# Order of one chunk's attention passes: products and folds between the links of the maximum chain, both weighings behind it

**Profile.** One profiled execution on the slowest core, in us unless ns is written; L12 is line 12 of the kernel. 1 busy time (PEld: TensorE's weight loads), 2 busy tenths in 40 slices (PEclk: granted clock), 3 DMA queues, 4 the chain that ended last, 5 costly groups with the idle time before them and its releaser, 6 DMA issues. The chain is left out here.

```text
span 6791.8 us, 56800 instructions
## 1 busy us (share of the span) xinstructions
PE 3634.3 (54%) x14811; PEld 2821.0 (42%) x14811; DVE 3299.9 (49%) x6546; ACT 1409.7 (21%) x3123; POOL 3389.9 (50%) x3358
## 2 busy tenths in 40 slices
PE   1373266661100455553667776686666649764442
PEld 1263155550000444442445554574554539333331
DVE  7594344443100345556667776436677761222225
ACT  0000122211100111111344443333444423210000
POOL 4787766667888355552145553004554500036772
PEclk9655676765655577766888888897888879887675
DMA  1142144341100233333355554115555530233333
GB/s 38 25 102 43 36 116 118 115 98 16 32 2 2 73 93 95 93 93 67 122 156 166 173 163 112 55 47 160 160 167 160 161 85 0 115 119 93 93 93 52
DMA packets 289801, 630.58 MB, mean 93 GB/s; under 512 B 79692, under 2 KB 134320, under 8 KB 286384
## 3 DMA queue, kind: packets, MB, share of 16 engines
q0 software_dynamic: 168256, 437.11, 25.2%
q1 hardware_dynamic: 121328, 190.89, 8.7%
HBM read 560.35 MB, written 66.48 MB: 92 GB/s over the span
## 5 line engine op out<-in xcount | busy, mean ns | idle before, releaser
L875 PE MATMUL edge_sums<-edge_rows,edge_hot 128*128 128x272 f32 (+3 forms) x4640 | 1498.5, 485 | 928.5 <-issue 219.9
L809 POOL DMA_INDIRECT edge_rows<-kv_rows,dst_index x928 | 879.8, 948 | 1462.5 <-POOLq L89 667.2
L875 PEld LDWEIGHTS edge_sums<-edge_rows,edge_hot 128*128 128x128 f32 x4640 | 1093.4, 244 | 1231.9 <-issue 420.7
L809 POOL DMA_INDIRECT edge_rows<-rel_rows,dst_other_index x464 | 464.4, 1001 | 750.9 <-ACTq L89 559.1
L809 POOL DMA_INDIRECT edge_rows<-xl_rows,dst_index x464 | 454.9, 980 | 462.9 <-PE edge_sums L875 260.5
L1116 PE MATMUL edge_own_rows<-dst_x,edge_hot_t 128*128 x1856 | 595.8, 479 | 139.8 <-DVE edge_rows L949 88.3
L809 POOL DMA_INDIRECT edge_rows<-rows,src_index x464 | 456.2, 983 | 225.9 <-issue 131.2
L1116 PEld LDWEIGHTS edge_own_rows<-dst_x,edge_hot_t 128*128 128x128 f32 x1856 | 436.3, 245 | 270.7 <-issue 192.5
L1032 DVE TENSOR_TENSOR edge_rows<-edge_rows,edge_turn_p 128x2048 f32<-128x2048 f32 x174 | 396.6, 2280 | 186.1 <-ACT edge_rows L1195 185.7
L211 POOL DMA_INDIRECT table_dst<-proj_dst_put_stage x350 | 418.1, 1195 | 97.8 <-issue 86.2
L885 DVE TENSOR_TENSOR l_acc<-l_acc,edge_sums 128x258 f32 (+1 forms) x464 | 198.0, 427 | 436.4 <-PE edge_sums L875 183.6
(11 more groups left out here) (391 smaller groups left out, 5661.3 us busy)
## 6 DMA issues: line engine op xcount, KB each, us to landing
edge_where<-local_dst SPq DMA_DIRECT2D x174, 256.0 KB
dst_rank_keys<-in_dst SPq DMA_DIRECT2D x85, 312.5 KB
rel_rows<-proj_out SPq DMA_DIRECT2D x25, 1024.0 KB, 3.8
edge_where<-local_src SPq DMA_DIRECT2D x58, 256.0 KB
edge_rows<-kv_rows,dst_index POOLq DMA_INDIRECT x928
kv_rows<-proj_out SPq DMA_DIRECT2D x50, 260.0 KB, 2.0
edge_rows<-rows,src_index POOLq DMA_INDIRECT x464
edge_rows<-xl_rows,dst_index POOLq DMA_INDIRECT x464
```

The costliest lines, as they stand in the source:

```text
L809: pool.indirect_dma_start(out=self.rows[:, h * U + b, 0:self.width], out_offset=None, in_=self.source[:, :], in_offset=bass.IndirectOffset ...
L875: last = nc.tensor.matmul(sums[p % len(sums)][:, 0:width], self.hot[s % 2][:, 2 * (p % 4) + i, :], self.half(s)[:, 2 * (p % 4) + i, first: ...
```

**Old kernel.**

- median of three runs: 6776.8 us
- the profiled execution's own time: 6793.74 us
- its span: 6791.8 us
- PE, PEld (matmuls, weight loads) busy: 54%, 42%
- DVE (VectorE) busy: 49%
- ACT (ScalarE) busy: 21%
- POOL (GpSimd) busy: 50%
- mean granted clock of TensorE: 0.736 of full speed

**Task.**

```python
q = (xn @ wq[l] + bq[l]).reshape(n, H, DH)
k = (xn @ wk[l] + bk[l]).reshape(n, H, DH)
v = (xn @ wv[l] + bv[l]).reshape(n, H, DH)
scores = jnp.einsum('ehd,ehd->eh', q[dst], k[src]) * scale
m = jax.ops.segment_max(scores, dst, num_segments=n)
ex = jnp.exp(scores - m[dst])
z = jax.ops.segment_sum(ex, dst, num_segments=n)
attn = ex / z[dst]
agg = jax.ops.segment_sum(attn[:, :, None] * v[src], dst, num_segments=n)
h = h + agg.reshape(n, TD) @ wo[l] + bo[l]
```

**Change tried.** The loop over the steps is split in two. The order for sums stays as it was. For products VectorE's order in a step becomes: product 0, `runs`, product 1, fold 0, `links` and `face`, adds 4 and 5, product 2, `form` and `lower`, adds 6 and 7, product 3, fold 1, weighing 0, `fix`, weighing 1, adds 0 to 3. Before, it was product 0, `runs`, adds 4 and 5, `links` and `face`, adds 6 and 7, `form` and `lower`, product 1, fold 0, product 2, weighing 0, product 3, fold 1, weighing 1, `fix`, adds 0 to 3. TensorE's order follows: the pairs of chunk d are issued as two, one and one about `send`, `expand` of the third batch and `spread`, and `expand` of the fourth batch stands ahead of `scale` and `turn_back`.

```diff
--- before.py
+++ after.py
@@ -1043,10 +1043,44 @@
             def add(p, n):
                 add_to_node(nc, dve, acc, n, sums, width, p, summed, stored)
 
-            for f in range(CHUNKS + 2):
+            def step_dot(f):
                 c, d = f - 1, f - 2
-                if chunk(f) and dot:
+                if chunk(f):
                     multiply(4 * f)
+                if chunk(c):
+                    runs(c)
+                if chunk(f):
+                    multiply(4 * f + 1)
+                    fold(2 * f)
+                if chunk(c):
+                    links(c)
+                    face(c)
+                if chunk(d):
+                    tiles = e.node_tiles(nc, dve, 2 * d + 1)
+                    add(8 * d + 4, tiles[0])
+                    add(8 * d + 5, tiles[1])
+                if chunk(f):
+                    multiply(4 * f + 2)
+                if chunk(c):
+                    form(c)
+                    lower(c)
+                if chunk(d):
+                    add(8 * d + 6, tiles[2])
+                    add(8 * d + 7, tiles[3])
+                if chunk(f):
+                    multiply(4 * f + 3)
+                    fold(2 * f + 1)
+                if chunk(c):
+                    weigh(2 * c)
+                    tiles = e.node_tiles(nc, dve, 2 * c)
+                    fix(c, tiles[0])
+                    weigh(2 * c + 1)
+                    dve.wait_ge(fixed, c + 1)
+                    for n in range(4):
+                        add(8 * c + n, tiles[n])
+
+            def step_sum(f):
+                c, d = f - 1, f - 2
                 if chunk(c):
                     runs(c)
                 if chunk(d):
@@ -1062,30 +1096,15 @@
                 if chunk(c):
                     form(c)
                     lower(c)
-
                 if chunk(f):
-                    if dot:
-                        multiply(4 * f + 1)
-                        fold(2 * f)
-                    else:
-                        total(2 * f)
-                if chunk(c) and not dot:
+                    total(2 * f)
+                if chunk(c):
                     e.mark(nc, dve, 2 * c, summed)
-
-                if chunk(f) and dot:
-                    multiply(4 * f + 2)
-                if chunk(c):
                     weigh(2 * c)
-                    if not dot:
-                        e.mark(nc, dve, 2 * c + 1, summed)
-
+                    e.mark(nc, dve, 2 * c + 1, summed)
                 if chunk(f):
-                    if dot:
-                        multiply(4 * f + 3)
-                        fold(2 * f + 1)
-                    else:
-                        total(2 * f + 1)
-                        bend(f)
+                    total(2 * f + 1)
+                    bend(f)
                 if chunk(c):
                     weigh(2 * c + 1)
                     tiles = e.node_tiles(nc, dve, 2 * c)
@@ -1093,6 +1112,12 @@
                     dve.wait_ge(fixed, c + 1)
                     for n in range(4):
                         add(8 * c + n, tiles[n])
+
+            for f in range(CHUNKS + 2):
+                if dot:
+                    step_dot(f)
+                else:
+                    step_sum(f)
 
         @block.tensor
         def _(pe):
@@ -1153,8 +1178,35 @@
                 for n in numbers:
                     e.add_pair(nc, pe, 4 * s + n, sums, stored, summed, first, width)
 
-            expand(0)
-            for f in range(CHUNKS + 2):
+            def step_dot(f):
+                c, d = f - 1, f - 2
+                if chunk(c):
+                    turn_scores(c)
+                if chunk(f):
+                    expand(4 * f + 1)
+                if chunk(d):
+                    pairs(2 * d + 1, (0, 1))
+                if chunk(c):
+                    send(c)
+                if chunk(d):
+                    pairs(2 * d + 1, (2,))
+                if chunk(f):
+                    expand(4 * f + 2)
+                if chunk(c):
+                    spread(c)
+                if chunk(d):
+                    pairs(2 * d + 1, (3,))
+                if chunk(f):
+                    expand(4 * f + 3)
+                if chunk(c):
+                    scale(c)
+                    turn_back(c)
+                if chunk(f):
+                    expand(4 * f + 4)
+                if chunk(c):
+                    pairs(2 * c, (0, 1, 2, 3))
+
+            def step_sum(f):
                 c, d = f - 1, f - 2
                 if chunk(c):
                     turn_scores(c)
@@ -1168,20 +1220,23 @@
                     spread(c)
                 if chunk(d):
                     pairs(2 * d + 1, (2, 3))
-
                 if chunk(f):
                     expand(4 * f + 2)
                 if chunk(c):
                     scale(c)
                     turn_back(c)
-
                 if chunk(f):
                     expand(4 * f + 3)
-
-                if chunk(f):
                     expand(4 * f + 4)
                 if chunk(c):
                     pairs(2 * c, (0, 1, 2, 3))
+
+            expand(0)
+            for f in range(CHUNKS + 2):
+                if dot:
+                    step_dot(f)
+                else:
+                    step_sum(f)
 
         @block.scalar
         def _(act):
```

**Predicted.** DVE and PE taking turns was taken to bound the chunk. About 26 us a chunk, 2.8 less, over 58 chunks gives 160 us, taken as 155: 6,622 us, range 6,540 to 6,740.

**After the run.** New time over old: 1.0075, so slower.

The changed kernel takes 6833.1 us (median of eight runs, 6828.35 to 6838.4), the kernel before 6784.2 in the same series: ratio 1.0075, interval 1.0064 to 1.0086. It is slower by 0.75%, where 2.3% faster was forecast. The profiled execution has a span of 6832.2 us.

What follows compares the result with a forecast made beforehand.

Steps and rivals of the forecast that it cites:

- What bounds a chunk: In both product passes: no engine is full; the order in which DVE and PE take turns bounds the chunk.
- the three idle times: DVE idling before three adds, said to lie in one chunk between first and second product: 1.08, 2.53 and 1.29 us.
- What the order is worth: Both product passes: transfers to PE and back run under products and a fold; about 26 us a chunk, 2.8 less.
- the walk: Reading through the new order of a chunk: 21 us DVE work, about 1 wait, some 3 of gaps, about 24.8 us.
- the wait of 1 us forecast ahead of the second product: In each chunk of the new order, DVE waits about 1 us for the second product's operands.
- DVE waits about 1 us for the second product's operands and little at the links: All the DVE waits listed for a chunk of the new order, besides some 3 us of gaps.
- still fits: POOL starts a gather every 1.25 us, 20 us for a chunk's 16, which fits, though released closer to their use.
- The downside named: Third and fourth batch's gathers land after DVE wants them; with low clock 30 us a chunk, 6,850 us; slower 0.08.
- a lower clock at the late pairs: First two pairs slow: costs about 2 us before the last adds and next turn, gives about 1 back.
- some 4 us of idling ahead of these pairs: PE idles some 4 us before the first half's pairs, which wait for a weighing behind the last fold; clock falls.

**Why the prediction was wrong.**

**The main cause.** VectorE's third product of a chunk (keys times queries for its third batch of four tiles) waits for TensorE's third `expand`, the matmuls that spread the queries to the edges of the third batch. The signal of that `expand` (the raising of the semaphore that VectorE waits for) comes about 8 us after its matmuls have run: at 3844.11 us for matmuls that ended at 3836.4 in one chunk, and 7.9 us late in the median. In these passes TensorE's signals are held back while GpSimd issues a long row of gathers without a pause, and most come together about 3 us after the row's last gather has started. The new order makes that row twelve gathers long in nearly every chunk, and asks for the `expand` before it is over. With one wait added on GpSimd that cut the row to eight, the same order took 6602.6 us in place of 6833.1. With no gathers in the two product passes it took 6502.4 us, and every signal of TensorE came within 0.02 us of its work.

**What bounds a chunk: right.** The forecast said that no engine is full and that the taking of turns between VectorE and TensorE sets the time. VectorE's work is 21 us of a chunk before and after. One reading under it was loose: the three idle times that it added to 4.9 us come from two chunks, and the 1.08 us stands ahead of the last add before a first product, not between the first product and the second; 3.8 us lie there.

**What the order is worth: right, for a kernel without gathers.** Hiding the transfers of the maximum chain under products and folds was to take 28.8 us a chunk to about 26. With the gathers of the product passes left out of both kernels, the new order was faster by the same 2.8 us a chunk (23.55 against 26.35; 6502.4 against 6651.0 us, one run each). Only the difference agrees: both chunks are some 2.4 us shorter than the walk's. And it agrees in part by luck, since the wait of 1 us forecast ahead of the second product is in neither trace of the new order (at most 0.3 us in 610). In the real kernel too the waits ahead of the adds shrank, from 130.7 to 40.1 us in 610 us of a pass.

**The step that failed: "DVE waits about 1 us for the second product's operands and little at the links".** That list of waits has nothing ahead of the third product. The walk took a matmul's end in the records for the moment at which others may go on, and beside gathers it is not. The missing term is the late signal: 5.9 us of waiting ahead of the third product in a chunk (122.0 us in 610). By the runs with and without gathers, they cost the old order 2.4 us a chunk and the new one 6.0. The loss of 3.6 is more than the 2.8 gained. The chunk grew by 0.75 us, which over 58 chunks is some 44 us; the kernel is 49 us slower.

**GpSimd "still fits": true as busy time, and beside the point.** Sixteen gathers at 1.25 us are 20 us, and they do fit. What counted was how they stand in a row. With both weighings behind the last fold the first half's pairs come later, and the gathers that they release start only 3.1 us before product 0, where it was 5.3 (a gather at 3827.17 for a product at 3830.26; before, 3807.76 for 3813.06). Three batches are then issued without a pause. With the first weighing alone put back before the last fold the kernel took 6541.1 us: its gathers went out eight in a row, and no such wait was left.

**The downside named was the wrong one with nearly the right size.** The forecast's way to slower was that rows released late land after VectorE wants them, at 30 us a chunk. A chunk did take 29.5 us. But the last recorded landing of the third product's rows was at 3835.32, and the product started at 3844.21. With the gathers of the next batches held back and these rows gathered as before, the wait fell from 122.0 to 28.7 us in 610. And gathers that moved an eighth of the bytes changed nothing (54 us over the kernel before, against 49).

**The clock.** The forecast took about 1.2 us a chunk net for a lower clock at the late pairs. In the changed kernel's chunk at 3830 us, sixteen matmuls of pairs took 6.86 us from 3822.90 on, where twelve took 2.91 us before the change: by estimate 3 us lost, where about 2 was forecast. But the clock had not fallen for the reason given, some 4 us of idling ahead of these pairs. TensorE stood still there for 2.31 us, and its clock was low already (window and length; busy us of PE, PEld, DVE, ACT and POOL, with counts; granted clock, DMA share, GB/s):

```profile
3812.00:3828.00 16.00, 9.75 (x23) 7.18 (x24) 13.07 (x18) 8.71 (x18) 4.62 (x5) 0.50 0.33 101
```

The granted clock (0.50, which is 1.2 GHz) is the lower level over these 16 us. It fell at 3811.8, while TensorE stood still from 3807.73 to 3815.94, and again at 3842.5, while it stood still from 3840.39 to 3847.56, across the wait for the late signals. The Trainium skill (TensorE: Matmul & The Clock Gate, HAM oscillation — how this bites in real kernels) describes a kernel in which the wait for data between groups of matmuls sends the clock back to its lower level each time; the trace agrees, with 8.21 and 7.17 us of standing still. A term for the clock was in the sum, and it was not what turned the sign.

**What stays open.** The runs show that the gathers hold the signals, and that neither their bytes nor their landing does it. They do not show by what path, nor whether the last results of the matmuls or only the signals come late, since the profile models the ends of matmuls. They do not show why TensorE is hit and VectorE not (its product 1 was signalled 0.02 us after its end in the same row). Nor do they show what starts and what ends the hold, and the length of the row cannot be all of it. In these passes most of it ends when GpSimd pauses, and GpSimd pauses because it waits for one of the held signals. But in the last pass of the kernel before, in one row of 44 gathers from 6290.1 to 6346.9 us, signals came in time as late as 6322.67 and 6324.23; then a pair that ended at 6325.08 was signalled at 6329.88, while gathers went on at 6328.15, 6329.40 and 6330.66. And in the old order, rows cut by pauses of 0.65 and 1.01 us still had an `expand` that ended at 3823.12 signalled at 3827.25. Whether `expand` placed earlier on TensorE would be signalled in time was not tried.

**What to carry to other kernels.**

Before an order is changed by the ends of matmuls in the records, set the semaphores' times beside them wherever GpSimd gathers: a wait that the profile puts down to "remote" while the data had long landed is the sign. Where it is there, try gathers in shorter rows with a pause between them (here eight, not twelve, with pauses of 1.5 us and more), even at the price of a wait, as long as they still land in time. And when a reordering delays what releases a ring, ask how it regroups the transfers, not only whether they still fit.

**What the runs showed of the hardware.**

- TensorE's signals came within 0.02 us of the work without gathers. In a row of twelve gathers they were up to 8.4 us late, and spread's came 3.1 to 3.3 us after the row's last gather had started. In the changed kernel no signal was late whose work ended in the first 5.4 us of a row; in the last pass, signals came in time 34 us into a row.
- None of VectorE's 359 recorded signals from 3500 to 4050 us in the changed kernel was more than 0.02 us late, and none of ScalarE's 148.
- TensorE's signals were as late (up to 8.4 us) with gathered rows of 65 numbers (35 GB/s) as with 520 (159 GB/s). A gather of 128 rows took 0.95 us on GpSimd and the next started 1.25 us after it with either.
- A batch's first recorded landing came 2.8 us after its first gather was issued (3827.17 to 3829.94). The Trainium skill (DMA: Bandwidth & Descriptors, Anatomy of one DMA — SWDGE (gpsimd) path) gives a fixed cost of about 2.0 us for a transfer that GpSimd issues, most of it completion; that is of the same order, and where the two differ the measured 2.8 us holds.
